# Expert blocks of 256 rows in 71 places, in place of 512 rows in 39 places

## What was changed

The block becomes `ROWS` = 256 rows (`RT` = 2 tiles of 128), and the number of places goes from 39 to 71. Everything that is cut by block follows: operand tiles, loads and stores of rows, zeroing, and the counting of blocks per expert (32 steps in place of 16). Weights are still loaded and split once per block. The owner's number, which the sync engine read for `w1` and again for `w2`, is now read once and kept in a register. Buffers are laid out anew (`yrow` and `past` at the place of `xrow`), with the number of buffers unchanged.

```diff
-    PLACES = (TOP * B * T - NX) // BANK + NX
-    SURE = TOP * B * T // BANK
+    ROWS = BANK // 2
+    RT = ROWS // P
+    STEPS = B * T // ROWS
+    PLACES = (TOP * B * T - NX) // ROWS + NX
+    SURE = TOP * B * T // ROWS
...
-        xb_hi1 = sb("xb_hi1", [P, BANK], F32R)
-        xb_lo1 = sb("xb_lo1", [P, BANK], F32R)
+        xb_hi1 = sb("xb_hi1", [P, ROWS], F32R)
+        xb_lo1 = sb("xb_lo1", [P, ROWS], F32R)
         top[0] = logit_at
-        hid = sb("hid", [P, 2, FC, BANK])
-        yrow = sb("yrow", [P, 2, PER, E])
+        hid = sb("hid", [P, 2, FC, ROWS])
+        top[0] = xrow_at
+        yrow = sb("yrow", [P, 2, RT, E])
...
             def first_weights(b, u):
 
                 wait_from(sp, w1_low, b - 1)
-                e = sp.value_load(owner[0:1, b:b + 1], min_val=0, max_val=NX - 1)
+                e = expert[b] = sp.value_load(owner[0:1, b:b + 1], min_val=0, max_val=NX - 1)
                 sp.dma_start(w1raw[:, u, :], w1_d[bass.ds(e, 1), :, :].rearrange("a p c -> p (a c)")
                              ).then_inc(w1raw_in[u], 16)
 
             def second_weights(b, u):
 
                 wait_from(sp, y_made, b - 1)
-                e = sp.value_load(owner[0:1, b:b + 1], min_val=0, max_val=NX - 1)
-                sp.dma_start(w2b[:, u, :], w2_d[bass.ds(e, 1), :, :].rearrange("a p c -> p (a c)")
+                sp.dma_start(w2b[:, u, :], w2_d[bass.ds(expert[b], 1), :, :].rearrange("a p c -> p (a c)")
                              ).then_inc(w2b_in[u], 16)
...
             def block_rows(b, v):
                 wait_from(sp, xb_psum, b - (ROWS_AHEAD - 1))
-                sp.dma_start(placed[:, v, :, :], xp_v[:, PER * b:PER * b + PER, :]).then_inc(rows_in[v], 16)
+                sp.dma_start(placed[:, v, 0:RT, :], xp_v[:, RT * b:RT * b + RT, :]).then_inc(rows_in[v], 16)
...
-                    nc.scalar.activation(hid[:, u, c, :], ps[:, H_BANK[c], :], ACT.Gelu,
+                    nc.scalar.activation(hid[:, u, c, :], ps[:, H_BANK[c], 0:ROWS], ACT.Gelu,
                                          bias=b1b[:, u, c:c + 1]).then_inc(hid_made, 1)
...
-                for t in range(PER):
+                for t in range(RT):
                     mm = nc.tensor.transpose(ps[:, XB_BANK[v % 2], t * P:(t + 1) * P], placed[:, v, t, :], ident[:, :])
                 mm.then_inc(xb_psum, 1)
...
-                    product(ps[:, H_BANK[c], :], ((w1b[:, u, f], w1b[:, u, FF + c * P:FF + (c + 1) * P]),
+                    product(ps[:, H_BANK[c], 0:ROWS], ((w1b[:, u, f], w1b[:, u, FF + c * P:FF + (c + 1) * P]),
                                                   (xb_hi[u][:, :], xb_lo[u][:, :]))).then_inc(hid_psum, 1)
...
-                for t in range(PER):
+                for t in range(RT):
                     for c in range(FC):
                         mm = nc.tensor.matmul(ps[:, Y_BANK[u], t * P:(t + 1) * P], hid[:, u, c, t * P:(t + 1) * P],
                                               w2b[:, u, c * P:(c + 1) * P], start=(c == 0), stop=(c == FC - 1))
```

More of the change, by code:

```diff
@@ L140, in build @@
         headT = sb("headT", [P, 2, T])
+        xrow_at = top[0]
         xrow = sb("xrow", [P, XR, PER, E])
@@ L165, in build @@
         w1raw = sb("w1raw", [P, 2, RAW1])
-        xb_hi0 = sb("xb_hi0", [P, BANK], F32R)
-        xb_lo0 = sb("xb_lo0", [P, BANK], F32R)
+        xb_hi0 = sb("xb_hi0", [P, ROWS], F32R)
+        xb_lo0 = sb("xb_lo0", [P, ROWS], F32R)
         xb_hi, xb_lo = (xb_hi0, xb_hi1), (xb_lo0, xb_lo1)
@@ L203, in build @@
         counts = sb("counts", [P, 2, NX])
-        over_by = sb("over_by", [P, NX, BLOCKS])
+        over_by = sb("over_by", [P, NX, STEPS])
         ends = [sb(f"ends{n}", [P, NX]) for n in range(2)]
@@ L208, in build @@
         pad_f = sb("pad_f", [1, NX])
-        past = sb("past", [1, PLACES, NX])
         owner_f = sb("owner_f", [1, PLACES])
         num = sb("num", [P, PLACES])
-        steps = sb("steps", [P, BLOCKS])
+        steps = sb("steps", [P, STEPS])
         assert top[0] <= weights_end, (top[0], weights_end)
+        top[0] = xrow_at
+        past = sb("past", [1, PLACES, NX])
         top[0] = prob_at
@@ L250, in build @@
         skew = nc.dram_tensor("skew", [2 * H * P * ROW], F32)
-        x_place = nc.dram_tensor("x_place", [PLACES * BANK + BANK, E], F32)
-        y_place = nc.dram_tensor("y_place", [PLACES * BANK, E], F32)
+        x_place = nc.dram_tensor("x_place", [PLACES * ROWS + ROWS, E], F32)
+        y_place = nc.dram_tensor("y_place", [PLACES * ROWS, E], F32)
         w1_d = nc.dram_tensor("w1_d", [NX, P, RAW1], F32)
@@ L516, in store @@
                 sp.dma_start(out_v[:, PER * n:PER * n + PER, :], acc[:, PER * n:PER * n + PER, :]).then_inc(out_done, 16)
-            zeros = zero[:, :].unsqueeze(1).broadcast_to([P, PER, E])
-            zero_v = x_place[:, :].rearrange("(n p r) e -> n p r e", p=P, r=PER)
+            zeros = zero[:, :].unsqueeze(1).broadcast_to([P, RT, E])
+            zero_v = x_place[:, :].rearrange("(n p r) e -> n p r e", p=P, r=RT)
             def zero_block(n):
@@ L529, in zero_pads @@
                 for e in experts_of:
-                    row = sp.value_load(pad_row[0:1, e:e + 1], min_val=0, max_val=PLACES * BANK)
-                    sp.dma_start(x_place[bass.ds(row, BANK), :].rearrange("(p r) e -> p r e", r=PER), zeros).then_inc(zeroed, 16)
+                    row = sp.value_load(pad_row[0:1, e:e + 1], min_val=0, max_val=PLACES * ROWS)
+                    sp.dma_start(x_place[bass.ds(row, ROWS), :].rearrange("(p r) e -> p r e", r=RT), zeros).then_inc(zeroed, 16)
             def fetch_rows(n):
@@ L605, in _ @@
             sp.wait_ge(zero_made, 1)
+            expert = {}
             def first_weights(b, u):
                 wait_from(sp, w1_low, b - 1)
-                e = sp.value_load(owner[0:1, b:b + 1], min_val=0, max_val=NX - 1)
+                e = expert[b] = sp.value_load(owner[0:1, b:b + 1], min_val=0, max_val=NX - 1)
                 sp.dma_start(w1raw[:, u, :], w1_d[bass.ds(e, 1), :, :].rearrange("a p c -> p (a c)")
@@ L625, in block_rows @@
                 wait_from(sp, xb_psum, b - (ROWS_AHEAD - 1))
-                sp.dma_start(placed[:, v, :, :], xp_v[:, PER * b:PER * b + PER, :]).then_inc(rows_in[v], 16)
+                sp.dma_start(placed[:, v, 0:RT, :], xp_v[:, RT * b:RT * b + RT, :]).then_inc(rows_in[v], 16)
             def block_out(b, u):
                 sp.wait_ge(y_made, b + 1)
-                sp.dma_start(yp_v[:, PER * b:PER * b + PER, :], yrow[:, u, :, :]).then_inc(y_out[u], 16)
+                sp.dma_start(yp_v[:, RT * b:RT * b + RT, :], yrow[:, u, :, :]).then_inc(y_out[u], 16)
             def experts(b, u, v):
@@ L985, in high_part @@
                 wait_from(act, hid_psum, (b - 1) * FC)
-                nc.scalar.copy(xb_hi[u][:, :], ps[:, XB_BANK[u], :]).then_inc(xb_high, 1)
+                nc.scalar.copy(xb_hi[u][:, :], ps[:, XB_BANK[u], 0:ROWS]).then_inc(xb_high, 1)
             deviations(0, 0, 16)
@@ L1186, in routing @@
                     link(nc.vector.tensor_copy(num[:, :], numi[:, :]))
-                    link(nc.vector.tensor_scalar(steps[:, :], num[:, 0:BLOCKS], float(BANK), None, ALU.mult))
+                    link(nc.vector.tensor_scalar(steps[:, :], num[:, 0:STEPS], float(ROWS), None, ALU.mult))
                 elif q == 10:
-                    per_step = [P, NX, BLOCKS]
+                    per_step = [P, NX, STEPS]
                     dve.wait_ge(counts_taken, 1)
@@ L1205, in routing @@
                     link(nc.vector.tensor_tensor(first[:, :], ends[0][:, :], nblk[:, :], ALU.subtract))
-                    link(nc.vector.scalar_tensor_tensor(out=pad_f[:, :], in0=first[0:1, :], scalar=float(BANK),
+                    link(nc.vector.scalar_tensor_tensor(out=pad_f[:, :], in0=first[0:1, :], scalar=float(ROWS),
                                                         in1=counts[0:1, 1, :], op0=ALU.mult, op1=ALU.add))
                     nc.vector.tensor_copy(pad_row[:, :], pad_f[:, :]).then_inc(owner_made, 1)
-                    link(nc.vector.scalar_tensor_tensor(out=first[:, :], in0=first[:, :], scalar=float(BANK),
+                    link(nc.vector.scalar_tensor_tensor(out=first[:, :], in0=first[:, :], scalar=float(ROWS),
                                                         in1=counts[:, 0, :], op0=ALU.mult, op1=ALU.add))
@@ L1352, in low_x @@
                 wait_from(dve, hid_psum, (b - 1) * FC)
-                nc.vector.tensor_tensor(xb_lo[u][:, :], ps[:, XB_BANK[u], :], xb_hi[u][:, :].bitcast(F32),
+                nc.vector.tensor_tensor(xb_lo[u][:, :], ps[:, XB_BANK[u], 0:ROWS], xb_hi[u][:, :].bitcast(F32),
                                         ALU.subtract).then_inc(xb_low, 1)
@@ L1359, in block_y @@
                 wait_from(dve, y_out[u], k * 16)
-                nc.vector.tensor_tensor(yrow[:, u, :, :], ps[:, Y_BANK[u], :].rearrange("p (t e) -> p t e", t=PER),
```

(3 more changed lines are left out.)

## The computation

```python
x = hidden_states                                      # 32 x 256 rows of 128
router_logits = jnp.einsum('bth,eh->bte', x, router_w)
topk_values, topk_indices = jax.lax.top_k(router_logits, 2)
topk_weights = jax.nn.softmax(topk_values, axis=-1)
h1 = jnp.einsum('bth,efh->btef', x, w1) + b1           # 8 experts, 128 -> 512
h1 = jax.nn.gelu(h1, approximate=False)
expert_outputs = jnp.einsum('btef,ehf->bteh', h1, w2) + b2   # 512 -> 128
# each row takes the outputs of its two experts, weighted
```

## The kernel as it stood

| what | before |
|---|---|
| median of 3 runs | 1378.93 us (1376.33 to 1379.21) |
| profiled execution: its own time | 1379.33 us |
| profiled execution: span of the core | 1377.6 us |
| TensorE busy over the span | 1317.5 us (96%) |
| block stage, first product to the first one of the attention behind it | 657.82 to 926.44 us |
| one block to the next in it (store of `y` at 800.56 and at 807.40 us) | 6.84 us |
| TensorE busy, 800 to 820 us | 20.00 of 20.00 us |
| VectorE / ScalarE / GpSimd busy, 800 to 820 us | 3.99 / 9.80 / 5.24 us |
| share of the 16 DMA engines in use, 800 to 820 us | 0.58 (161 GB/s) |
| TensorE's granted clock, whole core | 0.982 of full speed |

### Profiler output for the unedited kernel

One profiled execution on the slowest core, in us unless ns is written; L12 is line 12 of the kernel. 1 busy time (PEld: TensorE's weight loads), 2 busy tenths in 40 slices (PEclk: granted clock), 3 DMA queues, 4 the chain that ended last, 5 costly groups with the idle time before them and its releaser, 6 DMA issues. The chain is left out here.

```text
span 1377.6 us, 34890 instructions
## 1 busy us (share of the span) xinstructions
PE 1317.5 (96%) x10589; PEld 1112.7 (81%) x10589; DVE 895.7 (65%) x3652; ACT 946.4 (69%) x2967; POOL 862.1 (63%) x1637
## 2 busy tenths in 40 slices
PE   5789998999999999998899999999999999999997
PEld 2467887888888888886899999988888888888885
DVE  5458886777778777776122222217888888888875
ACT  1567785787878777886544444448877778777784
POOL 5545665888787887884233323227777787787762
PEclk9889999999999999999899999999999999999998
DMA  8487777787777778777555555536787877778781
GB/s 263 120 249 215 217 210 228 204 235 220 214 224 213 219 213 227 226 214 204 155 166 164 168 165 164 163 108 178 199 231 206 232 205 226 208 215 230 208 228 49
DMA packets 456609, 274.95 MB, mean 200 GB/s; under 512 B 21180, under 2 KB 436839, under 8 KB 456424
## 3 DMA queue, kind: packets, MB, share of 16 engines
q1 hardware_dynamic: 448232, 255.92, 65.9%
q0 software_dynamic: 8192, 16.79, 3.9%
HBM read 124.19 MB, written 133.19 MB: 187 GB/s over the span
## 5 line engine op out<-in xcount | busy, mean ns | idle before, releaser
L928 ACT ACTIVATE prob<-logit,low 128x128 f32<-128x128 f32 x1024 | 401.4, 395 | 62.9 <-DVE low L1268 53.1
L1268 DVE CUSTOM_DVE_ANT_0 logit<-ps,extra 128x128 f32<-128x128 f32 x1024 | 255.5, 287 | 83.5 <-PE ps L1545 40.5
L797 POOL TENSOR_SCALAR prob<-prob,inv 128x128 f32<-128x128 f32 x512 | 187.5, 366 | 182.3 <-DVE inv L1285 181.6
L1545 PEld LDWEIGHTS ps<-qk 64*128 64x128 f32 x2048 | 166.9, 188 | 59.2 <-issue 47.4
L1545 PE MATMUL ps<-qk 64*128 64x256 f32 (+1 forms) x2048 | 203.2, 338 | 0.0
L1564 PE MATMUL ps<-probT,val 128*64 128x256 f32 (+1 forms) x2048 | 194.9, 332 | 3.5 <-DVE acc L1328 3.5
L1250 DVE TENSOR_TENSOR probT<-ps,keep 128x512 f32<-128x512 f32 x256 | 175.5, 686 | 31.2 <-PE ps L1532 28.7
L928 ACT ACTIVATION_READ_ACCUMULATOR prob<-logit,low 128x1 f32 x1024 | 193.5, 189 | 0.0
L799 POOL TENSOR_SCALAR prob<-prob,inv 128x128 f32<-128x128 f32 x512 | 186.8, 365 | 0.0
L918 ACT COPY qk<-ps 128x512 f32<-128x512 f32 x256 | 150.0, 586 | 41.5 <-PE ps L1545 28.6
L1564 PEld LDWEIGHTS ps<-probT,val 128*64 128x64 f32 x2048 | 127.1, 136 | 55.9 <-issue 2.2
(11 more groups left out here) (185 smaller groups left out, 2624.6 us busy)
## 6 DMA issues: line engine op xcount, KB each, us to landing
skew<-gst SPq DMA_DIRECT2D x384, 256.0 KB
extra<-skew SPq DMA_DIRECT2D x256, 256.0 KB, 3.5
w2b<-w_d SPq DMA_DIRECT2D x39, 320.0 KB, 3.4
rT<-r_hi SPq DMA_DIRECT2D x128, 80.0 KB
w1raw<-w_d SPq DMA_DIRECT2D x39, 258.0 KB, 2.8
placed<-x_place SPq DMA_DIRECT2D x39, 256.0 KB, 3.2
y_place<-yrow SPq DMA_DIRECT2D x39, 256.0 KB, 2.2
rT<-r_lo SPq DMA_DIRECT2D x64, 80.0 KB
```

Source lines behind the costliest of these rows:

```text
L797: nc.gpsimd.tensor_scalar(prob[:, h, 0:P], prob[:, h, 0:P], inv[:, h, 0:1], 1.0, ALU.mult, ALU.mult).then_inc(norm_made, 1)
L928: ins = nc.scalar.activation(prob[:, h % PB, cols], logit[:, h % LB, cols], ACT.Exp, scale=-1.0, bias=low[:, h % LB, t:t + 1], accum_out=t ...
L1268: ins = nc.vector.tensor_tensor_reduce(out=logit[:, h % LB, cols], in0=ps[:, b + n, cols], in1=extra[:, h, cols], scale=1.0, scalar=BIG, o ...
L1545: mm = nc.tensor.matmul(ps[:, S_BANK[pair % 2][n], cols], qk[rows, pair % 2, 0, q], qk[rows, pair % 2, 1, k], start=True, stop=True)
```

## Expected

A two-block loop through the `w2` load, 6.0 + 1.78 us, was taken as the bound. At 3.85 us per block the stage takes 273 us, 6 more, less 1 to 2 for filling and draining: 1383 us, range 1363 to 1399.

## Timing with the edit

New time over old: 1.0326, so slower.

The kernel after takes 1423.71 us (median of 8 runs, 1421.25 to 1427.99), the kernel before 1379.4 us over the same comparison: the ratio is 1.0326, with a 95% interval of 1.0308 to 1.0344. The change costs 44 us. The profiled execution took 1424.15 us, with a span of 1422.4 us.

The account below looks back on a forecast made before the run.

Parts of the forecast that it names:

- The direction: Whole kernel: slower by over 0.2% after the change, chance 0.54; faster by over 0.2% had 0.3.
- TensorE's own work: Block stage: by TensorE alone a block takes 3.5 us and 71 take 249 us, 18 us less than before.
- The new wait: Block stage: `w2` for block b+1 loads only after block b-1's output is moved; 6.0 us against TensorE's 5.25 of other work.
- From the store's issue to the landing of `w2`: Sync engine's list and load: about 2.0 us to the `w2` issue, in place of 2.73, then 3.4 us to land.
- Landing takes 3.4 us more: `w2` load, from issue to landing: 3.4 us, or 3.0 with half the row traffic around it.
- the forecast's 3.85 us per block: Block stage: between 3.9 us (landing 3.4) and 3.7 us (landing 3.0), giving a stage of 273 us.
- filling and draining: Ends of the block stage: smaller blocks give 1 to 2 us back.
- landings of 4 us: `w2` load: a fuller DMA lengthens its landings to 4 us, and the time is near 1400 us.
- The rival, DMA rate: Block stage, from the follow-ups: the DMA engines cannot bring the weights of 71 blocks faster; no chance given.

## Looking back

### Why the prediction was wrong

The forecast was 1383 us, in a range of 1363 to 1399; measured were 1423.7. The direction, to which it gave a chance of 0.54, was right, and so was the wait it named; the size was off by a factor of ten in the change (4 us forecast, 44 measured).

**TensorE's own work: right.** Forecast were 3.5 us per 256-row block by TensorE alone, from 1.78 us for eight output products and 0.12 us for each of the twelve 256-column products of the hidden layer. Unstalled blocks in the trace after follow each other 3.4 to 3.5 us apart. A kernel limited by that alone would have gained, by the forecast's count 18 us, as the row count fell by 9%.

**The new wait: right, and the main cause of the outcome.** Forecast was that `w2`, with two buffers, would be loaded too late, since its load is issued only when the output of the block before the last has been moved. Before the change `w2` landed 2.9 us ahead of its products in the median, after it 0.09 us ahead, and TensorE idled 56.8 us ahead of the output products where it had not idled at all. With a third `w2` buffer added to the kernel after, it took 1369.2 us in place of 1423.7: 54.5 us less, with the same bytes moved per block, against the 51.9 us by which the block stage had grown. The buffer wait accounts for the whole loss. By the Trainium skill, in "Perfetto Trace Analysis", section "Optimization Strategy", the same gap repeating on the engine that should be saturated can mean too few buffers; the trace agrees, with TensorE busy 32.5 of 40 us in the kernel after and 38.3 of 40 with the third buffer.

**From the store's issue to the landing of `w2`: the step that failed.** The sum took about 2.0 us from the store's issue to that of `w2`, 0.7 less than the 2.73 read in the trace before, since one register read of the sync engine was dropped; and it added "Landing takes 3.4 us more", with the hope of 3.0 "with half the row traffic around it". At the forecast's 3.85 us per block the two come to 5.3 us. Measured from the store's issue to the landing of `w2` were 6.20 us before and 5.98 after, in the median: the smaller block took off 0.2 us, not 0.9. What the loop of two blocks was made of:

| part, us | forecast | measured, median |
|---|---|---|
| output products, and until VectorE starts | 1.98 | 2.06 |
| move of the output | 0.43 | 0.45 |
| from the store's issue to that of `w2` | 2.0 | 2.15 |
| until `w2` is there and its products start | 3.3 (in the 3.85 us per block) | 4.03 (average 4.26) |
| loop of two blocks | 7.7 | 8.72 (average 8.99) |

A loop 1.0 us longer in the median is 0.5 us per block, 36 us in 71 blocks. The average block, 4.47 us, lies another 0.11 us above half the median loop, 8 us more. The stage began 6 us earlier, for a cause that stays open, where 1 to 2 us were forecast for filling and draining, and that gives 4 us back: 1383 + 36 + 8 - 4 = 1423 us.

The prediction also named the way in which it failed, landings of 4 us, but priced it too low, at a time near 1400. By its own terms the loop is then 1.98 + 0.43 + 2.0 + 4.0 = 8.4 us, 71 blocks take 299 us in place of 267, and the time is about 1409.

**Why issue and landing could not be added so.** The 3.4 us were measured where the register read stood between the loads: `w2` was issued 1.6 us behind `w1`. The change drops that read and `w2` is issued 1.0 us behind `w1`, but it lands hardly sooner. With the read put back, `w2` was issued 0.6 us later and was ready 0.5 us sooner after its issue; the kernel took 1424.8 us in place of 1423.7. So the part of the sum that credited the dropped read was wrong in kind, not in size: that time wasn't on the path. With the `w1` loads cut to an eighth, `w2` was ready 0.7 us sooner and the kernel took 1400.8 us. Both fit a queue that is served in order. The Trainium skill, "DMA: Bandwidth & Descriptors", section "Queues, rings and completion order", says that each DMA engine consumes descriptors in ring order; both runs agree with it.

So the landing is better counted from the issue of `w1`, the first of the three loads. From it to the landing of `w2` lie, in the median, 5.07 us before, with 834 KB in the three loads; 4.84 us after, with 706 KB; 4.96 us with the read put back, with the same 706 KB; and 4.11 us with `w1` cut to an eighth, with 480 KB. By the value before, the loop is 1.98 + 0.43 + 0.03 + 1.13 (to the issue of `w1`) + 5.07 + 0.09 (landing to the products, read in the trace after) = 8.7 us, as measured; that it meets the number so closely is partly luck, since the 5.07 us are those of a larger batch.

**The rival, DMA rate: refuted as the limit here.** The kernel after moved 192 GB/s from 700 to 740 us; with the third buffer it moved 232 GB/s in that stretch, with 0.82 of the DMA engines' time used. What mattered was the order and the moment of the loads. With the `w2` load issued first in each batch, with two buffers, the kernel took 1387.9 us: 36 of the 44 us back. Bytes count all the same where they are queued ahead of `w2` in the loop, as the 23 us of the smaller `w1` load show.

**The excess over the median: partly seen, partly open.** In 13 of the 69 loops the products started over 4.7 us after the issue of their `w2`, against the median of 4.03. In seven of them `w2` itself landed late, 0.09 us before the products. In the other six it had landed 1.4 to 3.0 us before them, and TensorE had no gap: it was still behind with earlier work. A second cost is TensorE's clock. Stretches after, same columns as above (length, busy time and instructions of PE, PEld, DVE, ACT and POOL, granted clock, DMA share, GB/s), at one stall of 2.83 us:

```profile
775.00:778.00 3.00, 0.56 (x5) 0.36 (x4) 0.01 (x1) 1.19 (x4) 2.00 (x3) 1.00 0.80 237
778.00:782.00 4.00, 3.61 (x18) 3.64 (x19) 0.00 (x0) 0.00 (x0) 2.01 (x3) 0.57 0.37 105
782.00:786.00 4.00, 4.00 (x38) 4.00 (x37) 1.27 (x3) 2.26 (x6) 0.00 (x0) 1.00 0.43 110
```

```profile
778.39 3.65 PE L1477 MATMUL ps<-w2b,hid 128*128 128x128 f32 x16 [2.83 <-issue]
```

Behind the stall the clock is granted at 0.57 over the stretch, which is mostly 1.2 GHz, and the sixteen records take 3.65 us in place of 1.95. Five blocks of the stage were slowed so, behind gaps of 1.9 to 2.8 us, by about 6 us in all (the excess of their output records' time over 1.95 us). Why single loads land late wasn't tried, and stays open.

### What to carry to other kernels

When work per block is halved and its weights are not, compare two numbers: the loop from one use of a buffer to the next (drain, move, issue list, queue, landing) and what the other engines do meanwhile; with two buffers that is twice the block's time, and it shrinks with the block. Count the landing of a load from the first issue of its batch, with all bytes ahead of it: here a load issued 0.6 us earlier behind the same loads landed only 0.1 us earlier. A third buffer for the operand that is freed last (54.5 us here), or its load first in the list (36 us), was worth more here than the shorter products, forecast to give 18 us.

### What the runs showed of the hardware

A register read of the sync engine moved the issue behind it by 0.6 us (2.73 us behind the store's in place of 2.15). Issued 0.6 us earlier without it, `w2` landed 3.8 us after its issue in place of 3.4, behind the same `w1` and row loads: 0.1 us earlier in all. The same 320 KB load landed in 3.1 us where the load ahead of it was 32 KB, and in 4.0 us where the DMA engines were in use 0.8 of the time (third buffer). And five times the granted clock of TensorE fell to 1.2 GHz behind a stall of 1.9 to 2.8 us, in a stage in which it was busy for four fifths of the time; other stalls of 1.9 to 2.1 us, and those of 1.5 us, left it at 2.4 GHz.
